# Top-1 experts stage: the product that masks the experts not chosen, on 32-row groups and by pairs of tiles, with the routing steps later in the batch

### What does this kernel compute?

```python
def _L1_ffn_ref(x, router_w, router_b, expert_w, expert_b):     # the stage "E"
    logits = jnp.einsum('bsd,ed->bse', x, router_w) + router_b   # 8 experts
    probs = jax.nn.softmax(logits, axis=-1)
    weights = jnp.max(probs, axis=-1)
    top1 = jnp.argmax(probs, axis=-1)
    y_all = jnp.einsum('bsd,eod->bseo', x, expert_w) + expert_b
    y = jnp.take_along_axis(y_all, top1[:, :, None, None], axis=2)[:, :, 0, :]
    return y * weights[:, :, None]
...
x = x + 0.5 * _L0_ffn_ref(_layernorm(x), ...)    # F
x = x + _L0_attn_ref(_layernorm(x), ...)         # R
x = x + 0.5 * _L0_ffn_ref(_layernorm(x), ...)    # F
x = x + 0.5 * _L1_ffn_ref(_layernorm(x), ...)    # E
x = x + _L1_attn_ref(_layernorm(x), ...)         # M
x = x + 0.5 * _L1_ffn_ref(_layernorm(x), ...)    # E
```

### Which lines change?

- The push is made with 32 rows instead of 128: 8 rows of flags, two rows of expert bias (high and low part) and zeros. The rows lie four times, in the four 32-row groups of a tile, each group holding the half of the experts that its product needs. The transposes give 128 rows (flags and ones, four times over), from a wider array of flags of 128x512 f16, of which VectorE writes 128x128 instead of 128x32.
- The pushes of two tiles are issued together after the products of the second one: four products, one for each row group, into four banks. Tiles rotate over three pairs of banks (0 to 5) instead of two, except at the ends of a stage; the transposes use bank 6. Tiles stay single in the second E's early batches, 0 and 1, and in the last two tiles of a stage.
- The transposes of a batch's flags come after the batch's own first tile and no longer after the last tile of the batch before. The logits of the next batch come after the third tile, not the first; their bias is one product for four tiles instead of four.
- On VectorE, layer-norm statistics stand ahead of `route`. Attention's start (its first products) stands one tile later. The batches of E are no longer a loop on TensorE but written out. Twelve small DMAs place the bias rows in the stage before.

```diff
+        def expert_banks(t):
+            if t < 2:
+                return t
+            if t < NS - 3:
+                return (2, 1, 0)[(t - 2) % 3]
+            if t < NS + SUB:
+                return t % 2
+            return (t - NS - SUB) % 3
+        def picked_before(t):
+            return 3 + max([s for s in range(t) if expert_banks(s) == expert_banks(t)], default=-1)
...
-            for b in range(3):
-                turn_x(3, b)
-            for b in range(3, NB):
+            turn_x(3, 0)
+            sp.wait_ge(s_erows, 3)
+            sp.wait_ge(s_blo, 2)
+            for i in range(4):
+                c = slice(i % 2 * BANK, (i % 2 + 1) * BANK)
+                row = i * E_GROUP
+                sp.dma_start(e_bias[row:row + E, :], bias_w[0:E, c]).then_inc(s_ebias, 16)
+                sp.dma_start(e_bias[row + E:row + E + 1, :], bias_w[32:33, c]).then_inc(s_ebias, 16)
+                sp.dma_start(e_bias[row + E + 1:row + E + 2, :], bias_w[64:65, c]).then_inc(s_ebias, 16)
+            for b in range(1, NB):
                 turn_x(3, b)
...
-                    act.activation(e_out[odd][0:E, :], bank(at)[0:E], ACT.Copy, scale=E_OUT).then_inc(s_eout, 1)
+                    act.activation(e_out[odd], bank(at), ACT.Copy, scale=E_OUT).then_inc(s_eout, 1)
...
-                    dve.tensor_tensor(by(e_not, SUB), by(e_rank, SUB), over(e_first, SUB, E), ALU.not_equal).then_inc(s_enot, 1)
+                    rank = e_rank.rearrange("p (q o e) -> p q o e", q=SUB, o=1).to_broadcast([P, SUB, P // E_GROUP, E])
+                    first = e_first.rearrange("p (q o c) -> p q o c", q=SUB, o=1).to_broadcast([P, SUB, P // E_GROUP, E])
+                    dve.tensor_tensor(e_not.rearrange("p (q o c) -> p q o c", q=SUB, c=E_GROUP)[:, :, :, 0:E], rank, first, ALU.not_equal).then_inc(s_enot, 1)
...
-                        if k == 0 and more:
-                            route(b0 + b + 1)
                         if k == 0 and b + 3 < last:
...
                             prep_bn(n0 + SUB * (b + 3), SUB * ((b + 3) % NB))
+                        if k == 0 and more:
+                            route(b0 + b + 1)
...
+                    router_bias = bias_w[:, E * C:E * C + E].rearrange("p (o e) -> p o e", o=1).to_broadcast([P, SUB, E])
+                    pe.matmul(by(bank(7, 0, SUB * E), SUB), ones, router_bias, start=True, stop=True)
                     for q in range(SUB):
-                        dst = bank(7, q * E, (q + 1) * E)
-                        pe.matmul(dst, ones, bias_w[:, E * C:E * C + E], start=True, stop=False)
-                        ins = three(dst, parts(s + q), ecols(E * C, E * C + E), False)
+                        dst, (hi, lo), (w_hi, w_lo) = bank(7, q * E, (q + 1) * E), parts(s + q), ecols(E * C, E * C + E)
+                        pe.matmul(dst, hi, w_hi, start=False, stop=False, skip_group_check=True)
+                        pe.matmul(dst, hi, w_lo, start=False, stop=False, skip_group_check=True)
+                        ins = pe.matmul(dst, lo, w_hi, start=False, stop=True, skip_group_check=True)
...
-                def products(t, s, k, halves=range(2)):
-                    pe.wait_ge(s_epick, t + 1)
+                def products(t, s, halves=range(2)):
+                    pe.wait_ge(s_epick, picked_before(t))
...
-                    for half_of in range(2):
-                        a = half_of * BANK
-                        ins = pe.matmul(bank(2 * (k % 2) + half_of), e_out[odd][:, k * P:(k + 1) * P], bias_w[:, a:a + BANK], start=False, stop=True)
-                    ins.then_inc(s_ey, 1)
+                    for i, k in enumerate(tiles):
+                        for half_of in range(2):
+                            rows = slice((2 * i + half_of) * E_GROUP, (2 * i + half_of + 1) * E_GROUP)
+                            ins = pe.matmul(bank(2 * expert_banks(b * SUB + k) + half_of), e_out[odd][rows, k * P:(k + 1) * P], e_bias[rows, :],
+                                            start=False, stop=True, skip_group_check=True)
+                        ins.then_inc(s_ey, 1)
...
-                            bias_and_others(b0 + b, k, odd)
-                        if k == (1 if first else 0) and more:
+                            if k == 0 and b > use:
+                                others(b0 + b)
+                            if use and b == 1 or not more and k > 1:
+                                bias_and_others(b0 + b, (k,), odd)
+                            elif k % 2:
+                                bias_and_others(b0 + b, (k - 1, k), odd)
+                        if k == (1 if first or use and b == 1 else 2) and more:
                             logits(b0 + b + 1, sx - SUB, nx)
-                        if k == 0 and not more and ph["next"] == ("M",):
+                        if k == 1 and not more and ph["next"] == ("M",):
                             attention(plan[ph["i"] + 1], 1, False)
-                        if k == 3 and more:
-                            others(b0 + b + 1)
...
+                    pe.wait_ge(s_epick, NS - 3)
                     q_proj(0, 5)
```

More of the change, by code:

```diff
@@ L25 @@
 W_DOWN = 1.0 / W_UP
-E_OUT = 2.0 ** 15
+E_OUT = 2.0 ** 14
+E_PUSH = 2.0 ** 16 - 2.0 ** 12
+E_GROUP = 32
 M_UP = 2.0 ** 12
@@ L200, in build @@
         e_first = carve(SUB)
-        e_not = carve(SUB * E, F16)
+        e_not = raw[:, 0:S // 2].bitcast(F16)
+        e_bias = raw[:, S // 2:S // 2 + BANK // 2].bitcast(F16)
         e_prob = [carve(SUB) for _ in range(2)]
@@ L328, in build @@
             "e_not_chosen_transposed", "e_not_chosen_rows")]
-        s_erows_in, s_erows = sem("e_rows_loaded"), sem("e_rows_set")
+        s_erows_in, s_erows, s_ebias = sem("e_rows_loaded"), sem("e_rows_set"), sem("e_bias_rows_placed")
         s_estep = sem("e_routing_step")
         E_STEPS = 4
+        def expert_banks(t):
[8 more added lines that the diff above has]
+            return 3 + max([s for s in range(t) if expert_banks(s) == expert_banks(t)], default=-1)
         s_ey, s_epick, s_ez, s_eadd = [sem(n) for n in ("e_experts_in_psum", "e_expert_picked", "e_weighted", "e_added")]
@@ L650, in body @@
                         if k == 16 and f and next_weights(ph, b):
-                            for t in e_out:
-                                pool.memset(t, 1.0).then_inc(s_erows, 1)
+                            pool.memset(e_not, 1.0 / E_OUT).then_inc(s_erows, 1)
+                            pool.memset(e_bias, 0.0).then_inc(s_erows, 1)
                 body(0, False)
@@ L862, in late_weights @@
                         act.wait_ge(s_bhi, 2)
-                        act.activation(bias_w[0:E, 0:E * C], e_rows[0:E], ACT.Copy, scale=-E_OUT).then_inc(s_erows, 1)
+                        act.activation(bias_w[0:E, 0:E * C], e_rows[0:E], ACT.Copy, scale=-E_PUSH).then_inc(s_erows, 1)
                     if k == 5 and j == 0:
@@ L946, in weights, with others @@
                     act.activation(e_prob[odd], e_rec, ACT.Copy, scale=0.5 * W_DOWN).then_inc(s_eprob, 1)
-                def others(b, odd, at=4):
+                def others(b, odd, at=6):
                     act.wait_ge(s_eoutp, b + 1)
@@ L980, in moe @@
                     begin(act, ph["i"])
-                    others(b0, 0)
+                    others(b0, 0, 4)
                 def body(b, odd, prep, more):
@@ L987, in body @@
                             weights(b0 + 1, 1)
-                        if k == 1 and prep and not (isinstance(b, int) and b == 0):
+                        late = use and isinstance(b, int) and b == 1
+                        if k == (1 if late else 0) and prep and not (isinstance(b, int) and b == 0):
                             x_upper(n0 + SUB * b + LEAD)
@@ L1625, in pick_expert @@
                     dve.wait_ge(s_ez, t + 1)
-                    experts = psum[:, 2 * (k % 2) * BANK:2 * (k % 2 + 1) * BANK]
+                    at = 2 * expert_banks(t)
+                    experts = psum[:, at * BANK:(at + 2) * BANK]
                     dve.tensor_reduce(e_pick[:, k * P:(k + 1) * P], experts.rearrange("p (e c) -> p c e", e=E), AX_X, ALU.max).then_inc(s_epick, 1)
@@ L1639, in moe @@
                 if use == 0 and start:
+                    dve.wait_ge(s_erows, 3)
                     route(b0)
@@ L2110, in logits @@
                     ins.then_inc(s_elg, 1)
-                def products(t, s, k, halves=range(2)):
-                    pe.wait_ge(s_epick, t + 1)
+                def products(t, s, halves=range(2)):
+                    pe.wait_ge(s_epick, picked_before(t))
                     for half_of in halves:
                         a = half_of * BANK
-                        three(bank(2 * (k % 2) + half_of), parts(s), ecols(a, a + BANK), True, False)
-                def bias_and_others(b, k, odd):
-                    if k == 0:
+                        three(bank(2 * expert_banks(t) + half_of), parts(s), ecols(a, a + BANK))
@@ L2120, in bias_and_others @@
```

(48 more changed lines are left out.)

### What did one profiled run look like?

One profiled execution on the slowest core, in us unless ns is written; L12 is line 12 of the kernel. 1 busy time (PEld: TensorE's weight loads), 2 busy tenths in 40 slices (PEclk: granted clock), 3 DMA queues, 4 the chain that ended last, 5 costly groups with the idle time before them and its releaser, 6 DMA issues. The chain is left out here.

```text
span 1589.6 us, 43810 instructions
## 1 busy us (share of the span) xinstructions
PE 1541.5 (97%) x15808; PEld 922.1 (58%) x15808; DVE 1260.2 (79%) x2662; ACT 936.1 (59%) x1826; POOL 935.5 (59%) x806
## 2 busy tenths in 40 slices
PE   7999999999999899799999999999999999999999
PEld 4666666666666666566666666666654434444444
DVE  7976776777877788786777777768778899999877
ACT  6755555555656344365555555556553388888842
POOL 2865756757754399775766756657456334444453
PEclk9999999999999999999999999999999899999999
DMA  4300000000001242100000000000001121112011
GB/s 163 106 8 5 7 0 7 7 0 7 8 1 34 53 84 67 42 6 3 8 1 7 7 0 7 7 0 8 5 12 31 44 61 37 39 39 62 9 42 60
DMA packets 74315, 43.34 MB, mean 27 GB/s; under 512 B 53818, under 2 KB 70842, under 8 KB 74052
## 3 DMA queue, kind: packets, MB, share of 16 engines
q1 hardware_dynamic: 74180, 41.56, 10.9%
HBM read 10.47 MB, written 2.10 MB: 8 GB/s over the span
## 5 line engine op out<-in xcount | busy, mean ns | idle before, releaser
L618 POOL TENSOR_TENSOR scratch<-scratch 128x512 f16<-128x512 f32 x379 | 441.6, 1166 | 375.4 <-ACT scratch L826 375.2
L1395 DVE SCALAR_TENSOR_TENSOR scratch<-psum,scratch 128x512 f32<-128x512 f32 x512 | 352.4, 689 | 235.8 <-PE psum L1979 213.4
L821 ACT ACTIVATE scratch<-psum 128x512 f32<-128x512 f32 x512 | 305.2, 597 | 394.9 <-PE psum L1979 394.0
L2021 PE MATMUL psum<-ffn_down_hi,scratch 128*128 128x128 f16 x2048 | 369.3, 219 | 0.3
L2023 PE MATMUL psum<-ffn_down_hi,scratch 128*128 128x128 f16 x2048 | 369.2, 219 | 0.0
L2022 PE MATMUL psum<-ffn_down_lo,scratch 128*128 128x128 f16 x2048 | 369.2, 219 | 0.0
L826 ACT ACTIVATE scratch<-scratch 128x512 f16<-128x512 f32 x512 | 318.6, 622 | 12.0 <-DVE scratch L1395 11.7
L2021 PEld LDWEIGHTS psum<-ffn_down_hi,scratch 128*128 128x128 f16 x2048 | 200.3, 98 | 59.1 <-POOL scratch L618 0.7
L2022 PEld LDWEIGHTS psum<-ffn_down_lo,scratch 128*128 128x128 f16 x2048 | 200.4, 98 | 58.0
L2023 PEld LDWEIGHTS psum<-ffn_down_hi,scratch 128*128 128x128 f16 x2048 | 200.4, 98 | 0.0
L1977 PE MATMUL psum<-x_hi,ffn_gate_hi 128*128 (+1 forms) x512 | 194.5, 380 | 1.5 <-ACT scratch L821 1.5
(11 more groups left out here) (223 smaller groups left out, 2703.8 us busy)
## 6 DMA issues: line engine op xcount, KB each, us to landing
scratch<-scratch SPq DMA_DIRECT2D x96, 128.0 KB, 2.7
raw<-in_ffn_w_dram SPq DMA_DIRECT2D x8, 768.0 KB, 4.2
ffn_up_hi<-scratch SPq DMA_DIRECT2D x32, 128.0 KB, 2.8
x_tok<-in_x_dram SPq DMA_DIRECT2D x8, 256.0 KB, 7.2
out_dram<-x_tok SPq DMA_DIRECT2D x7, 256.0 KB, 2.2
raw<-in_lin_dram SPq DMA_DIRECT2D x1, 1092.0 KB
x_hi<-scratch SPq DMA_TRANSPOSE x46, 2.3
x_lo<-scratch SPq DMA_TRANSPOSE x46, 2.3
```

Source lines behind the costliest of these rows:

```text
L618: pool.tensor_tensor(h_lo[r], h32[r], h_hi[r], ALU.subtract).then_inc(s_plo, 1)
L821: act.activation(gate_act[k % 2], bank(k % 2), ACT.Silu, scale=W_DOWN).then_inc(s_s, 1)
L1395: dve.scalar_tensor_tensor(h32[k % HSLOTS], bank(5 + k % 2), W_DOWN, gate_act[k % 2], ALU.mult, ALU.mult).then_inc(s_h, 1)
L2021: pe.matmul(dst, h_hi[r][:, cols], hi, start=k % FC == 0 and n == 0, stop=False, skip_group_check=True)
```

### How fast was the old version?

| | before |
|---|---|
| time, median of 3 (lowest to highest) | 1593.41 us (1593.11 to 1596.53) |
| profiled execution: time, span | 1591.5 us, 1589.6 us |
| busy, share of the span: TensorE / VectorE / ScalarE / GpSimd | 97% / 79% / 59% / 59% |
| pick over the experts, L1627, VectorE, 128x128 from 128x1024 | x64, median 1224 ns, 1186.6 to 1586.0 us |
| push product, L2123, TensorE, 128x512 f16 | x128, median 379 ns |
| transposes of the flags, L2130, TensorE, 128x128 | x64, median 219 ns |
| granted TensorE clock, 1190 to 1250 us | 1.00 |

### What did the forecast say?

TensorE paced a steady batch of E; after the change VectorE would, at 7.5 us instead of 8.17. Steady batches give 7 us, first and last 2, attention's later start and DMAs cost 1: 8 us less, 1585.5 us, between 1581 and 1592.

### Faster or slower?

About level: a run takes 0.48% less time than it did.

| | before | after |
|---|---|---|
| time, median (lowest to highest) | 1593.99 us (1592.54 to 1597.70), 6 runs | 1587.09 us (1585.18 to 1588.68), 6 runs |
| ratio to before | | 0.9952, 95% interval 0.9938 to 0.9966 |
| profiled execution: time, span | 1591.5 us, 1589.6 us | 1587.52 us, 1585.8 us |
| busy, share: TensorE / VectorE | 97% / 79% | 96% / 80% |

The medians lie 6.9 us apart, the means of the six runs 7.7 us, which is what the ratio compares. The forecast was 8 us, and a range of 1581 to 1592 us, which holds the measured 1587.09.

The account below looks back on a forecast made before the run.

Parts of the forecast that it names:

- TensorE's work: Steady batch of stage E: overlapping pushes take away about 1.2 us, shorter logits a little more, leaving some 6.9 us.
- 0.2 to 0.3 us for the four: TensorE's pushes in E: the four of a pair overlap in different row groups, 0.5 us in a batch.
- little more: Shorter logits on TensorE in a batch of E: a small saving beyond the pushes' 1.2 us, given no figure.
- VectorE's bound: Steady batch of E: 8.17 less 0.9 of waiting is 7.25 us, more flags add about 0.1; 7.5 us taken.
- should seldom wait: VectorE in E: with three pairs of banks, TensorE has a free pair while a pair's two picks run.
- 7 us from 11 steady batches: Both stages E: about 11 steady batches, each 0.65 us shorter, give 7 us.
- 2 us from first and last batches: Ends of both E: 2 us more gained; the program's last batches wait for TensorE at every tile.
- 1 us lost at the start of attention: M starting one tile later, and the bias rows' DMAs ahead of the first E, cost perhaps 1 us.
- The forecast's other side: Row groups run one after another, 0.86 us a pair; stages lose 0.2 us a batch, about 1597 us; slower by over 0.2%: 0.08.

### Why was the prediction right on the time, and which of its terms were not?

**The main cause.** A batch of the experts stage was set by TensorE, busy 8.08 of 8.20 us, while VectorE waited 0.62 and 0.29 us for pushes. The change took TensorE's work below VectorE's (busy 6.85 and 7.43 of 7.64 us), and VectorE bounds the batch now: with one of its steps made 0.38 us shorter the batch became 0.38 us shorter. The largest part of what TensorE was spared is that the four 32-row pushes of two tiles run at once. They last 0.39 us together and hold TensorE for 0.425 us. With all four in one row group they lasted 1.03 us, TensorE was busy 7.87 us of a batch of 7.87, and the kernel took 1594.42 us, ratio to before 1.0007; as changed it takes 1587.09 us, ratio 0.9952.

**What that doesn't show.** The run with one row group takes the overlap away from 32-row pushes; it doesn't put the 128-row pushes back, which cost less than four 32-row pushes in a row (two hold TensorE for 0.43 us, four in a row 1.065). Of the 1.56 us that TensorE's work in a batch shrank by, the pushes account for 0.87 (1.72 to 0.85 us), the stretch of the router logits for 0.50 (0.83 to 0.33) and the transposes of the flags for 0.19 (0.41 to 0.22). By an estimate from these rows, the rest of the change with pushes of the old length would already take TensorE's work from the 8.17 us of the old batch to 8.17 - 0.69 = 7.48 us, less than the 7.64 that VectorE takes. No run tried that, so how much of the gain needs the 32-row pushes is open.

**TensorE's work.** The forecast had 6.9 us of TensorE's work left in a batch; 6.85 was measured, in part by luck. The overlap was read from two 32-row products of attention that start 0.01 us apart, and it carries over to four. The Trainium skill, "TensorE: Matmul & The Clock Gate", section "Measured speedup vs the span model", gives 3.07 times for four such products of 512 columns; by the rows here it is 1.03 / 0.39, or 2.6 times. The forecast took 0.2 to 0.3 us for the four; they hold TensorE 0.425 us, since it also loses about 0.1 us ahead of them and 0.1 us behind. So the pushes gave 0.87 us a batch and not 1.2. The "little more" that the forecast had for the logits was 0.50 us, and the transposes, for which it had nothing, gave 0.19; that made up for it. Three bias products fewer, at 0.025 us from start to start, are 0.08 of the 0.50. The batch is also written out now and no longer a loop, and before the change the last four products ahead of the next full one took 0.52 us; no run separates the two.

**VectorE's bound.** The forecast was 7.5 us a batch; 7.64 was measured. This term was mis-sized: that VectorE "should seldom wait" held in steady batches, but the step with which it starts to select the expert (the first step behind the second pick of a batch) grew from 0.18 to 0.56 us. GpSimd's subtraction of 128x512 runs from 1221.36 to 1222.51 us, and the step, which reads two operands of SBUF, starts at 1222.00 and ends at 1222.56. In an earlier batch the subtraction ran from 1198.46 to 1199.61 us and the step from 1199.24 to 1199.66: it overlapped less and took 0.42 us, and its end lay 0.05 us behind the subtraction again. In the second E a step that started at 1566.27 us, under a subtraction from 1565.95 to 1567.11, took 0.89 us, to 1567.16. With that subtraction cut to a quarter of its columns, ending before the step, the step took 0.18 us and the batch 7.25 us. Before the change the pick ahead of the step ended just as the subtraction did, so nothing showed. The Trainium skill, "SBUF — State Buffer", section "Who interferes with whom", says that an instruction of VectorE with two SBUF inputs contends with one of GpSimd that reads SBUF, and its section "SBUF: two separate sides" that the one that starts later is blocked for the whole of the other; the trace agrees, with 0.38 us more for the step.

**How many batches and what the ends do.** The sum was split wrongly: the forecast had 7 us from 11 steady batches, 2 us from first and last batches, and 1 us lost at the start of attention. Nine batches ran steadily, at 0.47 to 0.54 us each, 4.5 us. The first E gained nothing: its 2.36 us were lost again as 0.71 us in its first batch, where VectorE waits 1.24 us for the first pair's push, and 1.58 us ahead of the first pick of its last. The second E gained 5.14 us, 1.59 of it at its start and 1.42 in its last two batches without layer-norm statistics (0.81, and 0.61 after tile 28), where VectorE has less to do. Together that is 5.2 us in the stages E, where the forecast had 8, losses included. That the total came near is in part luck: terms too large and too small offset each other, and 1.7 of the 6.9 us between the medians lie where nothing was traced to the change (below).

**The end of the first E.** Of the 32 tiles, 0 to 31, tile 29's products wait for tile 27's pick (2.15 us of idle TensorE), since the last three tiles go back to two pairs of banks, and both the push of tile 28 and attention's projections queue behind them. Undoing one alone moved the wait to the other: with single pushes in the last batch the pick came at once, but VectorE then waited 3.85 us for attention's projections, in part at a lower clock; with the projections put back one tile earlier, the push was waited for 1.88 us. With both, the pick came in time, but TensorE ran eight products 0.43 us apart, at half its clock, and the time from the pick of tile 24 to attention's first reduction stayed at 16.79 us (16.88 as changed, 15.34 before). So each of the two is waited for once the other is freed; that the seam would cost nothing with both freed is worked out at full clock (15.1 us), not shown.

**The forecast's other side.** Row groups running one after another were priced at 1597 us; the run that made them do so took 1594.42. The batch then took 7.87 us, not 0.2 us more than before: its pushes did cost 0.41 us more than before the change, but logits and transposes 0.69 us less.

**What stays open.** The stages E explain 5.2 of the 6.9 us between the medians. The rest lies outside them. The first pick of the first E came 1186.6 and 1188.7 us after the start in the two profiles of the kernel before, and 1185.0 to 1187.0 us in the seven of the changed kernel and its variants; the means are 1.7 us apart, which would be the rest, but two profiles that differ by 2.1 us don't show it. Attention (M) took 268.5 and 269.7 us before and 269.5 to 275.1 us in the seven, so it gave nothing. No run settles whether what remains belongs to the change.

### What carries over to other kernels?

When an engine's bound is lifted, compute the next bound from its rows with the waits taken out (8.17 - 0.9 gave 7.25 us here, and 7.25 was measured once a collision was gone), and then check what the faster pace puts side by side: two instructions that met end to end before may now overlap. When one change carries several edits, count what each takes from the bound: here the logits and the transposes gave 0.69 us a batch beside the 0.87 of the pushes.

Packing by row groups between full products paid with four products (0.425 us for four, against 0.43 for two of 128 rows); with two, 0.415 against 0.43 us, it bought nothing. Pairing also hid the way of the flags through ScalarE: with every tile pushed singly the kernel took 15.6 us more, from 0.81 us more of pushes a batch and 1.01 us of waiting for the flags. Count steady batches by the waits in their own rows, and price the ends of a stage separately, where fewer banks and the next stage's first work stand in the queue.

### What was not expected of the hardware?

- A step of VectorE on 128x32 elements took 0.56 us and not 0.18 in steady batches, and 0.42 and 0.89 us in two others; each time it ended 0.05 us behind GpSimd's subtraction.
- Between full products and 32-row products TensorE lost about 0.2 us in all, ahead of the push and behind it, at two products as at four.
- The four transposes of the flags held TensorE for 0.41 us with 8 output rows each and for 0.22 us with 128.
- TensorE's granted clock fell at the end of the first E in both kernels whose last batch was pushed singly. With that edit alone, after 0.51 busy of 2.00 us the next windows of 2 us had 0.58 and 0.57, and the products followed each other by 0.43 us, the pace of the lower level of 1.2 GHz. In the changed kernel 0.47 busy of 2.00 us (1246 to 1248) was followed by a window at 1.00, so what decides it is open. How much the edits there would free at the full clock is therefore an estimate.
